# A vision tower on one core: a product more ahead of each score unit, later statistics, and a token mix in two steps

**Profiler page.** One profiled execution on the slowest core, in us unless ns is written; L12 is line 12 of the kernel. 1 busy time (PEld: TensorE's weight loads), 2 busy tenths in 40 slices (PEclk: granted clock), 3 DMA queues, 4 the chain that ended last, 5 costly groups with the idle time before them and its releaser, 6 DMA issues.

```text
span 607.3 us, 9291 instructions
## 1 busy us (share of the span) xinstructions
PE 486.7 (80%) x3636; PEld 393.8 (65%) x3636; DVE 330.7 (54%) x666; ACT 230.9 (38%) x453; POOL 128.2 (21%) x216
## 2 busy tenths in 40 slices
PE   5376579988898988895659988662759999999996
PEld 3255355466446437574559878551759999999996
DVE  1633745633754772634343745646596656566564
ACT  1332134633553664565158476413322211211211
POOL 3531501111213421312051044213362000000000
PEclk9777555556656557775769989755799999999999
DMA  9243703131111110000010011011040000000000
GB/s 224 79 110 101 174 3 77 50 87 38 53 54 37 45 54 2 0 1 2 0 53 1 2 52 53 0 53 52 2 154 1 1 18 2 18 1 1 20 1 18
DMA packets 12620, 25.75 MB, mean 42 GB/s; under 512 B 2096, under 2 KB 8784, under 8 KB 12576
## 3 DMA queue, kind: packets, MB, share of 16 engines
q1 hardware_dynamic: 12576, 25.15, 15.0%
HBM read 19.73 MB, written 5.28 MB: 41 GB/s over the span
## 4 chain that ended last, share of the span: by engine, by line
PE 65%; DVE 20%; ACT 6%; issue 5%; POOL 3%; DMA 1%; DVEq 0%; SPq 0%; ACTq 0%; POOLq 0%
PE unit L540 15%; PE unit L542 14%; PE unit L541 14%; PE unit L664 6%; PE unit L636 4%; PE unit L594 3%; PE unit L653 3%; DVE st L1130 2%; ACT xn L875 2%; PE unit L567 2%; DVE ehl L1139 2%; DVE mx L1208 1%; DVE ehh L1138 1%; PE unit L744 1%; DVE X L1239 1%
## 5 line engine op out<-in xcount | busy, mean ns | idle before, releaser
L1208 DVE TENSOR_REDUCE mx<-unit 86x2 f32<-86x514 f32 x96 | 64.6, 688 | 39.8 <-PE unit L636 39.1
L1031 ACT ACTIVATE es<-unit,cst 128x258 f32<-128x258 f32 x72 | 30.3, 472 | 125.6 <-PE unit L542 125.6
L540 PE MATMUL unit<-XMh,We 128*128 128x258 f32 x256 | 72.6, 284 | 0.7 <-ACT es L1031 0.7
L541 PE MATMUL unit<-XMl,We 128*128 128x258 f32 x256 | 72.2, 282 | 0.0
L542 PE MATMUL unit<-XMh,We 128*128 128x258 f32 x256 | 72.1, 282 | 0.0
L959 ACT ACTIVATE P<-unit 86x516 f32<-86x516 f32 x96 | 54.9, 588 | 24.3 <-PE unit L653 24.0
L664 PE MATMUL unit<-P,Vt 86*32 86x128 f32 (+3 forms) x768 | 57.3, 391 | 0.3 <-ACT P L959 0.3
L1367 DVE SCALAR_TENSOR_TENSOR eg<-unit,cst,es 128x258 f32<-128x258 f32 x64 | 28.1, 481 | 50.5 <-PE unit L542 50.1
L636 PE MATMUL unit<-Kst,Qst 48*86 48x258 f32 x192 | 45.6, 485 | 11.7 <-DVE mx L1208 5.0
L653 PE MATMUL unit<-Qst,Kst 50*86 50x258 f32 x192 | 40.4, 418 | 13.2 <-DVE mx L1208 6.9
L540 PEld LDWEIGHTS unit<-XMh,We 128*128 128x128 f32 x256 | 48.4, 189 | 0.9 <-issue 0.9
(11 more groups left out here) (231 smaller groups left out, 1210.8 us busy)
## 6 DMA issues: line engine op xcount, KB each, us to landing
stage<-experts SPq DMA_DIRECT2D x9, 768.0 KB, 4.2
qk_scratch<-qh SPq DMA_DIRECT2D x16, 129.0 KB, 2.5
qk_scratch<-ql SPq DMA_DIRECT2D x16, 129.0 KB, 2.5
Qst<-qk_scratch SPq DMA_DIRECT2D x16, 129.0 KB, 2.6
Kst<-qk_scratch SPq DMA_DIRECT2D x16, 129.0 KB, 2.5
stage<-weights SPq DMA_DIRECT2D x3, 512.0 KB, 4.0
xps<-patches SPq DMA_DIRECT2D x4, 338.6 KB, 9.9
Qst<-qk_scratch SPq DMA_DIRECT2D x16, 64.5 KB, 2.6
```

The source lines that it names most:

```text
L540: pe.matmul(dst, lh, rh, start=first, stop=False)
L541: pe.matmul(dst, lh, rl, start=False, stop=False)
L1031: ins = act.activation(es[:, n % 2, m], UP_A[:, m, 0:TP], ACT.Silu, bias=cst[:, a:a + 1])
L1208: dve.tensor_reduce(mx[:, i % 2, n // 4, n % 4::4], u[0:TC, :, 0:T], AX, ALU.max).then_inc(v_free, 1)
```

**Old kernel.**

| | before |
|---|---|
| median of 3 runs | 603.64 us (601.58 to 604.39) |
| the profiled execution | 609.07 us, span 607.3 us |
| TensorE busy | 486.7 us (80%) |
| VectorE busy | 330.7 us (54%) |
| ScalarE busy | 230.9 us (38%) |
| GpSimd busy | 128.2 us (21%) |
| mean granted TensorE clock | 0.774 |

**Reference program.**

```python
h = h + attn(layernorm(h))                    # softmax(q k^T / 4) v, then wo; 16 heads, 257 x 257 scores each
x = layernorm(h)
xp = concatenate([0, x[:-1]])                 # the token before
xr = mu_r * x + (1 - mu_r) * xp
xk = mu_k * x + (1 - mu_k) * xp
h = h + sigmoid(xr @ W_r.T) * (square(relu(xk @ W_k.T)) @ W_v.T)
...                                           # layer 1: linear attention, gate, nine experts
```

**Modification.** Ahead of both score products of every `p1` and `p2` unit of the passes 1 to 7, the tensor engine makes one product of 128 rows, 128 columns and 258 moving columns of the weights `Woh` into the unit's buffer, which the scores then overwrite. The statistics after the attention and the feed-forward additions stand 1.2 steps later in the list than these additions. The token mix makes the operand of `r` first and that of `fk` in steps of its own (`mixk`, `mixlk`), with the semaphores counted twice for each image.

```diff
@@ -95,10 +95,10 @@
 
     "mT": 12.05, "LAG": 18.0, "pv": 4.2, "norm": 12.15,
 
-    "wo": 31.9,
+    "wo": 31.9, "st_late": 1.2,
 
     "FFN": 86.5, "FFN_STEP": 11.5, "FFN_LAST": 130.25,
-    "ln1": 0.0, "xf": 2.0, "mix": 4.0, "mixl": 5.5, "r": 8.5, "fk": 9.0, "fkl": 10.25, "kv": 13.0,
+    "ln1": 0.0, "xf": 2.0, "mix": 4.0, "mixk": 5.1, "mixl": 6.15, "mixlk": 7.15, "r": 8.5, "fk": 9.0, "fkl": 10.25, "kv": 13.0,
 
     "LAYER1": 129.5, "LAYER1_STEP": 5.0,
     "ln2": 0.25, "xt2": 2.75, "q1": 4.25, "v1": 5.25, "ke": 7.25, "kT": 8.75, "z": 9.1, "kvm": 9.25, "zn": 11.75,
@@ -143,12 +143,13 @@
     for b in range(B):
         at = 24 * b + lag + AT["wo"]
         yield at, ("wo", b)
-        yield at, ("st", 1, b)
+        yield at + AT["st_late"], ("st", 1, b)
         at = AT["FFN_LAST"] if b == B - 1 else AT["FFN"] + b * AT["FFN_STEP"]
         for name, step in (("ln1", ("ln", 1, b)), ("xf", ("xf", b)), ("mix", ("mix", b)), ("mixl", ("mixl", b)),
                            ("r", ("r", b)), ("fk", ("fk", b)), ("fkl", ("fkl", b)), ("kv", ("kv", b)),
-                           ("kv", ("st", 2, b))):
+                           ("mixk", ("mixk", b)), ("mixlk", ("mixlk", b))):
             yield at + AT[name], step
+        yield at + AT["kv"] + AT["st_late"], ("st", 2, b)
         at = AT["LAYER1"] + b * AT["LAYER1_STEP"]
         for name, step in (("ln2", ("ln", 2, b)), ("xt2", ("xt", 2, b)), ("q1", ("q1", b)), ("q1", ("k1", b)),
                            ("v1", ("v1", b)), ("v1", ("sq", b)), ("ke", ("ke", b)), ("ke", ("qe", b)),
@@ -557,6 +558,11 @@
         def tok(t):
             return slice(TC * t, TC * t + TC)
 
+        def keep_busy(u, n):
+
+            for k in range(n):
+                pe.matmul(u[:, k % 2, 0:TP], Woh[:, 0:128], Woh[:, 0:TP], start=True, stop=True)
+
         def flat(u):
             return u[:, :, :].rearrange("p b n -> p (b n)")
 
@@ -630,7 +636,11 @@
                     if i < NS:
                         pe.wait_ge(s_set, 4)
                         pe.wait_ge(s_fill, 1)
-                u = unit(step)
+                if i == 1 and n == 0:
+                    pe.wait_ge(w_hi, 2)
+                u = unit(step)
+                if i >= 1:
+                    keep_busy(u, 1)
                 for j in range(2):
                     heads = slice(64 * j, 64 * j + 3 * HD)
                     ins = pe.matmul(u[0:TC, j, 0:TP], Qst[i % NS][heads, n % 4, tok(n // 4)],
@@ -676,7 +688,9 @@
                 if kind == "r":
                     if b == 0:
                         pe.wait_ge(w_lo, 3)
-                    pe.wait_ge(mix_lo, b + 1)
+                    pe.wait_ge(mix_lo, 2 * b + 1)
+                else:
+                    pe.wait_ge(mix_lo, 2 * b + 2)
                 u = unit(step)
                 if kind == "r":
                     ins = token_major(u, xmh[:, 0], xml[:, 0], "r")
@@ -890,7 +904,7 @@
                 b = step[1]
                 u = full(step)
                 if b:
-                    act.wait_ge(mix_ok, b)
+                    act.wait_ge(mix_ok, 2 * b)
                 else:
                     act.wait_ge(s_scr[0], 64 * B)
                     act.wait_ge(s_scr[1], 64 * B)
@@ -966,11 +980,16 @@
                 act.activation(oh[:, q % 4, :], of[:, q % 2, :], ACT.Copy).then_inc(o_hi, 1)
             elif kind == "mix":
                 b = step[1]
-                act.wait_ge(mix_ok, b + 1)
+                act.wait_ge(mix_ok, 2 * b + 1)
+                if b:
+                    act.wait_ge(a_full, A_NO["r", b - 1] + 1)
+                act.activation(xmh[:, 0], xm[:, 0], ACT.Copy).then_inc(mix_hi, 1)
+            elif kind == "mixk":
+                b = step[1]
+                act.wait_ge(mix_ok, 2 * b + 2)
                 if b:
                     act.wait_ge(v_full, V_NO["fk", b - 1] + 1)
-                act.activation(xmh[:, :, :, :].rearrange("p a c t -> p (a c t)"),
-                               xm[:, :, :, :].rearrange("p a c t -> p (a c t)"), ACT.Copy).then_inc(mix_hi, 1)
+                act.activation(xmh[:, 1], xm[:, 1], ACT.Copy).then_inc(mix_hi, 1)
             elif kind == "r":
                 b = step[1]
                 u = full(step)
@@ -1245,20 +1264,24 @@
                     link(dve.memset(xf[:, :, 0:1], 0.0))
                 link(dve.tensor_tensor(dx[:, :, :], xf[:, :, 1:TP + 1], xf[:, :, 0:TP], ALU.subtract))
                 if b:
-                    dve.wait_ge(mix_lo, b)
-                for k, name in enumerate(("mu_r", "mu_k")):
-                    for c in range(2):
-                        ins = dve.scalar_tensor_tensor(xm[:, k, c], dx[:, c], cc(name)[:, c:c + 1], xf[:, c, 0:TP],
-                                                       ALU.mult, ALU.add)
+                    dve.wait_ge(mix_lo, 2 * b - 1)
+                for c in range(2):
+                    ins = dve.scalar_tensor_tensor(xm[:, 0, c], dx[:, c], cc("mu_r")[:, c:c + 1], xf[:, c, 0:TP],
+                                                   ALU.mult, ALU.add)
                 ins.then_inc(mix_ok, 1)
-                dve.wait_ge(mix_ok, b + 1)
-            elif kind == "mixl":
-                b = step[1]
-                dve.wait_ge(mix_hi, b + 1)
-                dve.tensor_tensor(xml[:, :, :, :].rearrange("p a c t -> p (a c t)"),
-                                  xm[:, :, :, :].rearrange("p a c t -> p (a c t)"),
-                                  xmh[:, :, :, :].bitcast(F32).rearrange("p a c t -> p (a c t)"),
-                                  ALU.subtract).then_inc(mix_lo, 1)
+            elif kind == "mixk":
+                b = step[1]
+                if b:
+                    dve.wait_ge(mix_lo, 2 * b)
+                for c in range(2):
+                    ins = dve.scalar_tensor_tensor(xm[:, 1, c], dx[:, c], cc("mu_k")[:, c:c + 1], xf[:, c, 0:TP],
+                                                   ALU.mult, ALU.add)
+                ins.then_inc(mix_ok, 1)
+                dve.wait_ge(mix_ok, 2 * b + 2)
+            elif kind in ("mixl", "mixlk"):
+                b, k = step[1], int(kind == "mixlk")
+                dve.wait_ge(mix_hi, 2 * b + 1 + k)
+                dve.tensor_tensor(xml[:, k], xm[:, k], xmh[:, k].bitcast(F32), ALU.subtract).then_inc(mix_lo, 1)
             elif kind == "fk":
                 b = step[1]
                 u = full(step)
```

**Effect.** Slower: a run takes 9.3% more time than it did.

| | before | after |
|---|---|---|
| median | 602.94 us (601.58 to 604.39) | 658.71 us (657.78 to 659.66) |
| the profiled execution | 609.07 us, span 607.3 us | 657.78 us, span 656.0 us |
| TensorE busy | 486.7 us | 553.2 us |
| VectorE busy | 330.7 us | 333.6 us |
| mean granted clock, whole span | 0.774 | 0.771 |

The time went up by 55.8 us, ratio 1.0925, 95% interval 1.0892 to 1.0957. The forecast was 589 us.

The account below looks back on a forecast made before the run. The prediction took TensorE to bound the score steps of the attention part, about 80 to 310 us. Its terms, -13, -16, +12, +4 and -2 us, summed to -15 us, giving 589 us, range 570 to 628 us.

Parts of the forecast that it names:

- That TensorE sets the pace of the score steps: Attention part, where only score steps run: TensorE sets the pace by itself, 24.00 of 24 us busy at clock 0.50.
- The price of a product: Full-row product ahead of both score units: 0.24 us a step at the high clock, 0.47 us at the low.
- The step at the high clock, 1.00 us: Score step with added products at the high clock: 1.00 us, still 0.24 us less than the present low-clock step.
- That full-row products bring the high clock, for three quarters of the rest: Attention part: of 135 us left at the low clock, 100 us turn high; score steps -13 us, projections -16 us.
- The strongest way to the other side, 632 us: Attention part: products too few to raise or hold the clock, costing 31 us; chance of slower by over 0.5%: 0.30.
- The statistics: Later statistics and split mix take VectorE work from ahead of score maxima that TensorE waits for: -2 us.

**Why the prediction was wrong.**

The main cause of the measured slowdown: an added product costs 0.63 us of TensorE's time between score units at the low clock and 0.40 us at the high one, and most of the 168 stand where TensorE is busy without a gap. A step of the list (two score units and one value product) went from 1.24 us to 2.50 us at the low clock. With the products alone put on the kernel before, the time rose from 602.5 to 663.9 us. (The form of a product is which part of the array it takes: all of it, halves of the rows as the scores do, or strips of columns as the value products do.)

- **That TensorE sets the pace of the score steps: right.** It was busy 24.00 of 24 us there before and 20.00 of 20 us after, and the time followed its step.
- **The price of a product: wrong, and the step that failed first.** The prediction took 0.12 us at the high clock and 0.24 us at the low one from unbroken expert products, whose weights are loaded beside the product before. The added product stands alone between units of another form. Its weight load starts only together with its own record (170.98 us and 170.99 us in the trace). Its load of 0.29 us and its moving columns so add up to 0.51 us, and the score unit behind, which loads late too, pays about 0.12 us. With 32 moving columns in place of 258 it still cost 0.44 us. Made as a pair in the scores' own form, with 258 moving columns each, it cost 0.22 us, and the kernel took 614.0 us in place of 658.7 us; as a pair of 64 rows and 128 weight columns, which fills the whole array, 0.25 us. The Trainium skill, "TensorE: Matmul & The Clock Gate", section "Step-by-step: what each phase is for", says that weights are pulled ahead of running products where the row groups do not conflict or the background buffer takes them. The trace agrees for products of one form, 0.21 us ahead, and shows no such lead for this product.
- **The step at the high clock, 1.00 us: wrong by the same term.** It measured 1.56 us, more than the 1.24 us of a bare step at the low clock. So even with the clock won, the score steps lose. Nor did the clock give enough elsewhere to pay for it: with three products ahead of each unit, at a mean clock of 0.92 in the attention part, the kernel took 630.6 us. A nearer price stood in the trace before: at 126.30 us, low clock, the first full-row product behind a value product took 0.38 us to the start of the next, where those behind it took 0.21 us, and the last one, at 128.83 us, took 0.35 us to the next score unit:

```profile
126.30 0.58 PE L540 MATMUL unit<-XTh,W0h 128*128 128x258 f32 x1
126.68 0.42 PE L541 MATMUL unit<-XTl,W0h 128*128 128x258 f32 x1
...
128.83 0.42 PE L542 MATMUL unit<-XTh,W0l 128*128 128x258 f32 x1
129.18 0.51 PE L636 MATMUL unit<-Kst,Qst 48*86 48x258 f32 x2
```

- **That full-row products bring the high clock, for three quarters of the rest: wrong.** The prediction set busy stretches of half-row products at 0.50 against an expert stage of full-row products at 1.00 and put the difference down to the rows. With one full-row product ahead of a unit the score stretches stayed at 0.50, and the mean clock of the attention part was 0.64, as it was without any. With two pairs of 48-row products ahead of each unit, none of them full-row, a score stretch ran at 1.00 and the attention part at 0.85 in the mean. Full-row products in greater number did come with it: with two ahead of each unit the kernel took 624.4 us, with three 630.6 us, both with score stretches at 1.00 and below the 658.7 us of one. That added products can hold the clock was right; which and how many was read from no row of these steps, and what decides it no run here settles. The Trainium skill, "TensorE: Matmul & The Clock Gate", section "Part 1: The HAM clock gate (the "warmup" mystery)", gives two levels, 1.2 and 2.4 GHz; the trace agrees, with pure stretches at 0.50 and at 1.00.
- **The strongest way to the other side, 632 us: right in its mechanism, too small.** The clock did stay low, but this rival priced 168 products at 0.24 us, 31 us in all; 61 us were measured for the products alone. At 0.63 us over the 76% of the part that ran at the low clock before, it would have been 80 us. It is less because not every product stands alone between score units and some fill a wait: beside the trace without products, 112 steps at the low clock lost 58 us, 0.52 us each.
- **The statistics: right in sign, too small, and not by the way that was named.** The prediction gave them 2 us, from shorter waits of TensorE for score maxima; the later statistics alone made the kernel 597.2 us, about 6 us faster than the 603.5 us beside it. The wait after the first output product fell from 1.83 to 0.38 us, but 1.25 us of it was met again a few steps later, and over the attention part TensorE's waits went only from 43 to 42 us. In the traces the part was 8 us shorter, and 7 us of this was TensorE's busy time for the same products, at a mean clock of 0.64 in place of 0.62, from 240 to 300 us at 0.81 in place of 0.68. So the sign was luck as far as the traces show, and why the clock was higher stays open. With the split mix as well the kernel took 595.9 us.

Added products that cost little did hold the clock: two pairs in the scores' form ahead of each unit gave a mean clock of 0.85 in the attention part and a step of 1.23 us, as long as the bare step at the low clock, and the kernel took 593.9 us in two runs. That is the lowest median, yet not to be told from the 595.9 us of the change without any product.

**What to carry to other kernels.**

Price an added matrix product by rows in which the form of the array changes before and after it, not by an unbroken run of one form: here the two differed by 0.63 us to 0.21 us. Before adding work to raise the clock, add its price at the high clock to the step at the high clock, and compare with the step as it is; here 1.56 us against 1.24 us settled it for the score steps, whatever the clock did. Test the parts of a bundled change apart: this one held a gain of 1.2% under a loss of 10%. And when a moved step wins time, sum the waits over the whole part: a wait that shrinks at one place can come back a few steps later, as 1.25 us of 1.45 us did here.

**What the runs showed of the hardware that was not expected.**

A full-row product with 128 weight columns, put alone between score tiles, takes 0.63 us at 1.2 GHz: 0.19 us go with 226 of its moving columns, 0.16 us with 96 of its weight columns, and 0.28 us are the remainder. As a pair of 64 rows each, with the same 128 weight columns and 258 moving columns, it takes 0.25 us. More work took less time: with two full-array products ahead of each unit the kernel took 624.4 us and with one 658.7 us, and a score stretch ran at 1.00 (2.4 GHz) with two and at 0.50 with one. Amounts in between do not settle: with one pair of 64 rows ahead of each unit four runs of one program took 601.7 to 616.6 us, and with one score-shaped pair ahead of each first-pass unit and two ahead of each second-pass unit nine runs took 603.3 to 623.8 us.
